# Attention: the V projection beside Q and K, both value products of a pair together, the output projection behind them

## The chip, the cores and the metric

One core of a Trainium2 chip runs the whole program. The metric is the device time of one execution in microseconds, as the median of several runs. Engines: PE is TensorE's matmul stream and PEld its weight loads, DVE is VectorE, ACT is ScalarE, POOL is GpSimd, SP is SyncE.

## The reference, cut to what matters

The program is four residual blocks: softmax attention, a mixture of experts, linear attention with an MLP, and the experts again. The change lies in the first block alone: x is (8, 512, 128), 16 heads of 64, causal.

```python
k = jnp.einsum('ahe,bce->bach', W_K, x)
q = jnp.einsum('ahe,bce->bach', W_Q, x)
v = jnp.einsum('ahe,bce->bach', W_V, x)
scores = jnp.einsum('bach,baCh->bacC', k, q)
masked = jnp.tril(scores) - 10000000000.0 * (1.0 - mask)
attn = jax.nn.softmax(masked / np.sqrt(d_head), axis=-1)
z = jnp.einsum('bach,bacC->baCh', v, attn)
out = jnp.einsum('ef,bcf->bce', W_O, z.transpose(0, 2, 1, 3).reshape(b, seq, -1))
```

The softmax runs over the query index C for each key index c, so the sums that divide the weights belong to keys, and the kernel scales the rows of V by their reciprocals instead of scaling the weights.

## The kernel before, in words

**Tiling.** A row is one batch element: 512 tokens in four tiles of 128. `each_row` (L440) runs rows 0 and 1, a loop of two passes over two rows each, and rows 6 and 7. A row has eight pairs of heads, g = 0 to 7, and each pair two halves, n = 2g and 2g+1. A half takes two of the four key tiles for both heads of the pair: a big and a small one, which are 512 and 128 columns wide in an even half and 384 and 256 in an odd one.

**PE in one half** (`row`, L1114). `scores` (L1069) makes 12 matmuls: three products (hi·hi, hi·lo, lo·hi) for each of two heads, big tile then small tile. The two heads use rows 0 to 63 and 64 to 127 of the array. In an even half `project_Q` (L1050) and `project_K` (L1055) of the next pair follow, three matmuls of 512 columns each, into `bankQ` and `bankK`. In an odd half the side work of the row stands there (transposes of the next row's normalised input at n = 5, `AHEAD_TR`; those of the last row's router at n = 9; router logits at n = 11; ranks at n = 15) and then `project_V` (L1061): six matmuls of 256 columns into `bankK` too, half of a quarter of V, where a quarter is four heads for all tokens. Each half ends in `PV(b, n-2)` (L1088), the value product of the half before last: eight matmul instructions into `bankZ`, the two heads in columns 0 to 63 and 64 to 127 of the array. In even halves `out_of(b, g-2)` (L1103) follows, eight instructions with all rows and columns.

**What follows PE.** DVE masks each of the four score tiles of a half and takes its maximum (L1307), in the order big, big, small, small, and inverts the sums of the half before (L1284). In an even half, after its four masks, it makes `Q_lo` and `K_lo` (L1274, L1279) from the banks and the copies that ACT has rounded. At the ends of some halves stand other DVE steps: statistics of the next row (n = 0), the residual `x_add` (n = 3), statistics of the last row for the router (n = 4, `route_stats`), the low part of the transposed next row (n = 5, `ahead.dve_low`), normalisation (n = 7), the router's steps (n = 11, 12, 13, 15). ACT runs the four exponentials of a half in the same order (L1225, k = 0 to 3). In an even half it copies `Q_hi` behind k = 0 (L1197) and `K_hi` behind k = 1 (L1201). In an odd half it copies V behind k = 1 (`evac_V`, L1203, L1208) and after k = 3 copies the finished `bankZ` to `zT` (`evac_z`, L1212). POOL scales V by the inverted sums (L1367).

**Order.** All queues run in the order written. What ties `bankK` together: `project_K` waits at L1057 until the V before it has been copied (`v_ready`), and `project_V` waits at L1150 until the K before it has been split (`k_ready`).

```python
pe.wait_ge(v_ready, START + b * PAIRS + g + 1)                     # project_K, L1057
pe.wait_ge(k_ready, START + b * PAIRS + g + (2 if ahead_too else 1))  # before project_V, L1150
```

## Time and profile before

| | us |
|---|---|
| median of 3 runs | 1605.3 (1599.21 to 1610.66) |
| the profiled execution | 1615.78 |
| its span | 1614.0 |
| PE busy in the span | 1394.6 (86%) |
| DVE, ACT, POOL busy | 847.5, 799.1, 567.8 |

The softmax attention runs from about 39 to 599 us of the span. PE's busy time is the union of its instructions, whose ends are modelled: overlapping matmuls count once, and a full PE row says that PE always had an instruction under way, not that its array was full. The start of one matmul to the start of the next is the firmer reading, and the text below uses starts. A wait is put down to the semaphore that came last. The granted clock is given as a share of 2.4 GHz, so that 0.50 is the lower of its two levels (1.2 GHz).

### The profile page before, as it was taken

How to read it: one execution, taken by the hardware profiler on the slowest of the kernel's cores; microseconds unless marked ns; L12 is line 12 of the kernel's file. 1: busy time of each engine (PE TensorE's matmuls, PEld its weight loads, DVE VectorE, ACT ScalarE, POOL GpSimd, SP SyncE). 2: the span in 40 equal slices, each digit the busy share in tenths (PEclk: the TensorE clock that was granted, in tenths of full speed). 3: DMA queues.
4: the chain of work that ended last, by engine and by line, in shares of the span. 5: the costliest groups of instructions: out<-in, count | busy, mean ns of one | idle time of the engine just before them, and what ended most of it. 6: DMA issues, size and time to landing. Idle time of an engine off the chain costs nothing. (4 is left out here: it accounts for less than half of the span.)

```text
span 1614.0 us, 31820 instructions
## 1 busy us (share of the span) xinstructions
PE 1394.6 (86%) x8877; PEld 1028.3 (64%) x8877; DVE 847.5 (53%) x3486; ACT 799.1 (50%) x2397; POOL 567.8 (35%) x902
## 2 busy tenths in 40 slices
PE   2899999999999975999759999999997877479990
PEld 2666666666666653888637767777675545268880
DVE  2567777676777753333343544435442676523344
ACT  1678777777777751344324444444443333234440
POOL 1112233242332332344313333233332477734440
PEclk7899999999999996999879999999998997789995
DMA  9000000000000001122110000000000000222225
GB/s 282 1 1 2 6 10 8 10 12 8 12 8 8 11 18 44 54 65 61 51 52 1 14 13 13 13 0 13 0 0 0 11 31 27 55 57 64 64 63 161
DMA packets 67751, 53.36 MB, mean 33 GB/s; under 512 B 7341, under 2 KB 60506, under 8 KB 67642
## 3 DMA queue, kind: packets, MB, share of 16 engines
q1 hardware_dynamic: 51840, 30.98, 7.3%
q0 software_dynamic: 8896, 17.84, 3.3%
q10 hardware_dynamic: 6906, 3.26, 0.8%
q8 instruction: 47, 0.77, 0.2%
q14 instruction: 62, 0.51, 0.1%
HBM read 30.00 MB, written 22.05 MB: 32 GB/s over the span
## 5 line engine op out<-in xcount | busy, mean ns | idle before, releaser
L1225 ACT ACTIVATE prob<-prob,negmax 128x512 f32<-128x512 f32 (+3 forms) x512 | 282.9, 555 | 122.2 <-DVE negmax L1307 122.2
L1307 DVE CUSTOM_DVE_ANT_0 prob<-bank,mask 128x512 f32<-128x512 f32 (+3 forms) x512 | 227.0, 480 | 109.2 <-PE bank L1082 108.6
L1367 POOL TENSOR_TENSOR Vs<-Vh_sb,rinv 128x256 f32<-128x256 f32 x128 | 78.0, 610 | 387.3 <-DVE rinv L1284 387.3
L975 POOL DMA_INDIRECT expert_out<-f_x_yb,f_x_to x142 | 136.1, 958 | 194.8 <-DVE f_x_yb L961 154.1
L1095 PE MATMUL bank<-prob,Vs 128*64 128x512 f32 (+3 forms) x1024 | 166.1, 445 | 2.8 <-ACT zT L1214 2.8
L1693 ACT ACTIVATE junk<-bank 128x128 f32<-128x128 f32 x256 | 67.4, 278 | 180.0 <-PE bank L1602 135.0
L654 POOL DMA_INDIRECT expert_in<-f_xn,f_slot x128 | 126.6, 989 | 43.1 <-issue 31.3
L899 PE MATMUL bank<-f_x_xbT,W_sb 128*128 128x256 f32 x568 | 138.1, 387 | 1.3 <-DVE f_x_xbT L935 1.3
L1095 PEld LDWEIGHTS bank<-prob,Vs 128*64 128x64 f32 x1024 | 62.1, 136 | 93.7 <-issue 81.9
L921 ACT ACTIVATE f_x_hid<-bank,cols 128x256 f32<-128x256 f32 x144 | 63.8, 474 | 107.4 <-PE bank L899 107.4
L899 PEld LDWEIGHTS bank<-f_x_xbT,W_sb 128*128 128x128 f32 x568 | 104.7, 194 | 13.8 <-DVE f_x_xbT L935 2.1
L921 ACT ACTIVATE prob<-bank,cols 128x256 f32<-128x256 f32 x140 | 62.0, 474 | 98.6 <-PE bank L899 98.6
L1731 POOL TENSOR_TENSOR ms<-ss,per_dim 128x4 f32<-128x4 f32 x64 | 14.7, 230 | 266.7 <-ACT junk L1693 266.7
L959 DVE CAST f_x_to<-f_x_this_to 128x1 int32<-128x1 f32 x142 | 21.8, 154 | 163.9 <-DMA expert_out<-f_x_yb,f_x_to 92.2
L1769 DVE TENSOR_TENSOR AT_sb<-bank,keep 128x512 f32<-128x512 f32 x64 | 44.2, 691 | 113.1 <-PE bank L1584 112.3
L1225 ACT ACTIVATION_READ_ACCUMULATOR prob<-prob,negmax 128x1 f32 x512 | 97.5, 190 | 0.0
L1082 PE MATMUL bank<-Q_hi,K_hi 64*128 64x512 f32 (+3 forms) x512 | 92.7, 359 | 3.5 <-issue 1.9
L1599 PEld LDWEIGHTS bank<-V_sb,AT_sb 128*128 128x128 f32 x512 | 78.7, 191 | 21.3 <-issue 19.1
L1599 PE MATMUL bank<-V_sb,AT_sb 128*128 128x128 f32 x512 | 91.0, 275 | 0.0
L1082 PE MATMUL bank<-Q_lo,K_hi 64*128 64x512 f32 (+3 forms) x512 | 82.8, 320 | 0.0
L1082 PE MATMUL bank<-Q_hi,K_lo 64*128 64x512 f32 (+3 forms) x512 | 82.8, 320 | 0.0
L907 PE MATMUL bank<-W_sb,f_x_hid 128*128 128x128 f32 x576 | 74.3, 283 | 4.2 <-DVE f_x_yb L961 1.7
(254 smaller groups left out, 3319.3 us busy)
## 6 DMA issues: line engine op xcount, KB each, us to landing
f_x_xb<-expert_in SPq DMA_DIRECT2D x73, 130.0 KB, 2.3
b_crows<-expert_out SPq DMA_DIRECT2D x18, 256.0 KB, 3.0
c_crows<-expert_out SPq DMA_DIRECT2D x16, 256.0 KB, 5.0
expert_out<-f_x_yb,f_x_to POOLq DMA_INDIRECT x142
x_sb<-in_L_attn_a_x_dram SPq DMA_DIRECT2D x8, 256.0 KB, 6.8
W_sb<-in_L_ffn_W_dram SPq DMA_DIRECT2D x1, 2048.0 KB, 10.0
expert_in<-f_xn,f_slot POOLq DMA_INDIRECT x128, 2.4
out_dram<-x_sb ACTq DMA_DIRECT2D x8, 256.0 KB, 4.1
```

Source lines behind the costliest of these rows:

```text
L654: pool.indirect_dma_start(xg, bass.IndirectOffsetOnAxis(ap=self.slot[:, u, t, k:k + 1], axis=0), self.norm.xn_sb[:, u, t, :], None).then_i ...
L899: nc.tensor.matmul(self.bankH[c][:, 0:BLK], W1_sb[:, e, c * P:(c + 1) * P], self.xbT[:, :], start=True, stop=True).then_inc(self.up_done[c ...
L907: mm = nc.tensor.matmul(self.bankY[:, t * D:(t + 1) * D], self.hid[:, c, t * P:(t + 1) * P], W2_sb[:, e, c, :], start=(c == 0), stop=(c == ...
L921: nc.scalar.activation(self.hid[:, c, :], self.bankH[c][:, 0:BLK], ACT.Relu, bias=b1_col[:, e * FC + c:e * FC + c + 1]).then_inc(self.hid_ ...
L975: pool.indirect_dma_start(yg, bass.IndirectOffsetOnAxis(ap=self.to[:, t:t + 1], axis=0), self.yb[:, t, :], None).then_inc(self.stored[t], 16)
L1082: mm = nc.tensor.matmul(bankS[which][a][:, 0:width[i]], left[r, g % 2, tile], right[r, g % 2, 0:width[i]], start=(right is Q_hi and left i ...
L1095: mm = nc.tensor.matmul(bankZ[heads, 0:width[tiles_of(m)[which]]], Vs[:, m % 4, AT[which], heads], prob[:, m % 4, a, columns_of(m, which)] ...
L1225: nc.scalar.activation(mine, mine, ACT.Exp, scale=-1.0, bias=negmax[:, n % 4, t, a:a + 1], accum_out=rowsum[:, n % 4, t, a:a + 1]).then_in ...
L1307: nc.vector.tensor_tensor_reduce(out=prob[:, n % 4, a, columns_of(n, which)], in0=bankS[which][a][:, 0:width[i]], in1=mask[:, T - width[i] ...
L1367: nc.gpsimd.tensor_tensor(Vs[:, m % 4, :, :].rearrange("p t (a d) -> p t a d", a=2), V_sb[:, quarter % 2, small:big + 1:big - small, pair] ...
L1599: mm = nc.tensor.matmul(o, AT_sb[:, s % 2, m, :], V_sb[:, i, h * DB:(h + 1) * DB], start=True, stop=(i == 0))
L1693: ins = nc.scalar.activation(junk[:, r % 2, m, :], bankOo[r % 2][:, m * DB:(m + 1) * DB], ACT.Square, accum_out=ss[:, r % 2, m:m + 1])
```

## The change

In an even half, scores are followed by `project_V`, then Q and K of the next pair. V for pair g is part (g + 1) % 2 of quarter (g + 1) // 2. In an odd half, scores are followed by both value products of the pair before, then the output projection of the pair before that one, then the row's side work with its waits. On ACT `evac_V` stands behind the exponential k = 0 of the even half, ahead of `Q_hi`; the copies of the transposed inputs stand at the end of their half, behind `evac_z`. The prologue makes half of the first V instead of the whole. DVE, POOL and SP are unchanged.

```diff
@@ PE, row @@
+                    def V_of(g):
+                        return (g + 1) // 2, (g + 1) % 2
                             scores(b, n)
-                            ahead_too = g < PAIRS - 1 or not last
-                            if n % 2 == 0 and ahead_too:
+                            if n % 2 == 0:
+                                if g == PAIRS - 1 and last:
+                                    continue
+                                quarter, part = V_of(g)
+                                project_V(u if quarter < NT else 1 - u, quarter % NT, part)
...
                                     project_Q(b + 1, 1 - u, 0)
                                     project_K(b + 1, 1 - u, 0)
-                            if n % 2 == 1:
-                                if ahead_too:
-                                    pe.wait_ge(q_ready, START + b * PAIRS + g + 2)
-                                if n == AHEAD_TR and not last:
-                                    ahead.pe_transpose(pe, b + 1, 1 - u)
...
-                                quarter = g // 2 + 1
-                                if quarter < NT or not last:
-                                    pe.wait_ge(k_ready, START + b * PAIRS + g + (2 if ahead_too else 1))
-                                    project_V(u if quarter < NT else 1 - u, quarter % NT, g % 2)
-                            if n >= 2:
+                                continue
+                            if g >= 1:
+                                PV(b, n - 3)
                                 PV(b, n - 2)
                             elif not first:
-                                PV(b - 1, HALVES + n - 2)
-                            if n % 2 == 0 and n >= 4:
-                                out_of(b, n // 2 - 2)
-                            elif n % 2 == 0 and not first:
-                                out_of(b - 1, PAIRS + n // 2 - 2)
+                                PV(b - 1, HALVES - 2)
+                                PV(b - 1, HALVES - 1)
+                            if g >= 2:
+                                out_of(b, g - 2)
+                            elif not first:
+                                out_of(b - 1, PAIRS + g - 2)
+                            if n == AHEAD_TR and not last:
+                                pe.wait_ge(q_ready, START + b * PAIRS + g + 2)
+                                ahead.pe_transpose(pe, b + 1, 1 - u)
...
@@ PE, before and after the rows @@
+                    project_V(0, 0, 0)
+                    project_Q(0, 0, 0)
+                    project_K(0, 0, 0)
                     each_row(pe, row)
                     PV(B - 1, HALVES - 2)
+                    PV(B - 1, HALVES - 1)
                     out_of(B - 1, PAIRS - 2)
-                    PV(B - 1, HALVES - 1)
                     out_of(B - 1, PAIRS - 1)
@@ ACT, row: inside the loop over the exponentials k @@
+                                if n % 2 == 0 and ahead_too and k == 0:
+                                    quarter, part = (g + 1) // 2, (g + 1) % 2
+                                    if quarter < NT:
+                                        evac_V(b, quarter, part)
+                                    else:
+                                        evac_V(b + 1, 0, part)
                                 if n % 2 == 0 and ahead_too and k < 2:
                                     evac = (evac_Q, evac_K)[k]
...
-                                if n == AHEAD_TR and k == 0 and not last:
-                                    ahead.act_evacuate(act, b + 1, 1 - u, xnT_ready)
-                                if n == ROUTE_TR and k == 0 and not first:
-                                    route.norm.act_evacuate(act, b - 1, 1 - u, route.xnT_ready)
-                                if n % 2 == 1 and k == 1:
...
                             if n % 2 == 1 and n >= 3:
                                 evac_z(b, (n - 3) // 2)
...
+                            if n == AHEAD_TR and not last:
+                                ahead.act_evacuate(act, b + 1, 1 - u, xnT_ready)
+                            if n == ROUTE_TR and not first:
+                                route.norm.act_evacuate(act, b - 1, 1 - u, route.xnT_ready)
+                            if n == ROUTE_LOGITS and not first:
+                                route.act_exp(act, b - 1, 1 - u)
```

## Rows read from the trace of the kernel before

**Rows 1.** Waits, 180 to 390 us: who waited for whom, us, times, longest.

```profile
PE bank L1082 <- issue: 1.9, 1, 1.9
```

**Rows 2.** PE's timeline, one pair: start us, us, engine line op out<-in xcount.

```profile
249.95 0.50 PE L1082 MATMUL bank<-Q_hi,K_hi 64*128 64x512 f32 x2
...
250.52 0.39 PE L1082 MATMUL bank<-Q_hi,K_lo 64*128 64x512 f32 x2
...
250.81 0.27 PE L1082 MATMUL bank<-Q_lo,K_hi 64*128 64x128 f32 x2
250.92 0.27 PE L1082 MATMUL bank<-Q_hi,K_lo 64*128 64x128 f32 x2
251.13 0.50 PE L432 MATMUL bank<-a_xnT_hi,A_hi 128*128 128x512 f32 x1
251.47 0.41 PE L433 MATMUL bank<-a_xnT_lo,A_hi 128*128 128x512 f32 x1
...
251.94 0.40 PE L432 MATMUL bank<-a_xnT_hi,Wv_hi 128*128 128x512 f32 x1
...
252.72 1.30 PE L1095 MATMUL bank<-prob,Vs 128*64 128x512 f32 x8
...
255.04 0.44 PE L1082 MATMUL bank<-Q_hi,K_hi 64*128 64x384 f32 x2
...
256.11 0.39 PE L432 MATMUL bank<-WVT_hi,a_xnT_hi 128*128 128x256 f32 x1
...
257.02 1.30 PE L1095 MATMUL bank<-prob,Vs 128*64 128x384 f32 x8
258.25 0.50 PE L1082 MATMUL bank<-Q_hi,K_hi 64*128 64x512 f32 x2
```

**Rows 3.** DVE's timeline in the same pair, same columns; idle time before in brackets.

```profile
251.11 0.69 DVE L1307 CUSTOM_DVE_ANT_0 prob<-bank,mask 128x512 f32<-128x512 f32 x1 [0.81 <-PE bank L1082]
...
254.36 0.69 DVE L1279 TENSOR_TENSOR K_lo<-bank,K_hi 128x512 fp32r<-128x512 f32 x1 [0.50 <-ACT K_hi L1201]
254.97 0.86 DVE L319 BATCH_NORM_STATS2 a_bn<-x_sb 128x6 f32 x4
...
256.31 0.56 DVE L1307 CUSTOM_DVE_ANT_0 prob<-bank,mask 128x384 f32<-128x384 f32 x1
```

**Rows 4.** ACT's timeline in the same pair, same columns.

```profile
251.84 0.72 ACT L1225 ACTIVATE prob<-prob,negmax 128x512 f32<-128x512 f32 x1 [0.38 <-DVE negmax L1307]
...
252.56 0.58 ACT L1197 ACTIVATE Q_hi<-bank 128x512 fp32r<-128x512 f32 x1
...
253.04 0.71 ACT L1225 ACTIVATE prob<-prob,negmax 128x512 f32<-128x512 f32 x1
...
253.75 0.58 ACT L1201 ACTIVATE K_hi<-bank 128x512 fp32r<-128x512 f32 x1
...
256.92 0.62 ACT L1225 ACTIVATE prob<-prob,negmax 128x384 f32<-128x384 f32 x1 [1.82 <-DVE negmax L1307]
```

**Rows 5.** Timeline of the stage's start, where PE waits for a copy of V.

```profile
45.08 0.60 ACT L1208 ACTIVATE Vh_sb<-bank 128x512 f32<-128x512 f32 x1 [2.46 <-PE bank L434]
45.73 0.58 PE L432 MATMUL bank<-WVT_hi,a_xnT_hi 128*128 128x256 f32 x1 [0.69 <-ACT Vh_sb L1208]
```

**Rows 6.** Groups of ACT by form, 180 to 390 us: xcount | busy us, mean ns | idle before.

```profile
L1225 ACT ACTIVATE prob<-prob,negmax 128x384 f32<-128x384 f32 x50 | 30.4, 610 | 40.3 <-DVE negmax L1307 40.3
L1225 ACT ACTIVATE prob<-prob,negmax 128x256 f32<-128x256 f32 x49 | 24.3, 498 | 0.0
```

**Rows 7.** PE's timeline, the side work of half 5: transposes, then V.

```profile
204.56 0.66 PE L412 MATMUL bank<-ident,a_xn 128*128 128x128 f32 x4
204.97 0.36 PE L432 MATMUL bank<-WVT_hi,a_xnT_hi 128*128 128x256 f32 x1
```

**Rows 8.** Stretches: us, busy us by engine (instructions), granted clock, DMA share, GB/s.

```profile
53.00:56.00 3.00, 1.05 (x8) 0.88 (x8) 2.85 (x15) 1.24 (x6) 0.00 (x0) 1.00 0.03 8
320.00:330.00 10.00, 9.95 (x62) 7.14 (x64) 6.13 (x28) 5.13 (x16) 2.69 (x5) 0.83 0.04 12
```

More of the change, by code:

```diff
@@ L1161, in _ @@
+                            if n == ROUTE_LOGITS and not first:
+                                pe.wait_ge(q_ready, START + b * PAIRS + g + 2)
+                                route.pe_logits(pe, b - 1, 1 - u)
+                            if n == ROUTE_RANK and not first:
+                                pe.wait_ge(q_ready, START + b * PAIRS + g + (1 if last else 2))
+                                route.pe_rank(pe, b - 1, 1 - u)
                     ahead.pe_transpose(pe, 0, 0)
@@ L1163, in _ @@
                     pe.wait_ge(ahead.lo_ready, START + 1)
-                    for part in range(2):
-                        if part == 0:
-                            project_Q(0, 0, 0)
-                            matmul3(bankK[:, :], WKT_hi[:, 0, :], WKT_lo[:, 0, :], ahead.hi[:, 0, :],
-                                    ahead.lo[:, 0, :]).then_inc(k_done, 1)
-                            pe.wait_ge(k_ready, START + 1)
-                        else:
-                            pe.wait_ge(v_ready, START + 1)
-                        project_V(0, 0, part)
+                    project_V(0, 0, 0)
+                    project_Q(0, 0, 0)
+                    project_K(0, 0, 0)
                     each_row(pe, row)
                     PV(B - 1, HALVES - 2)
+                    PV(B - 1, HALVES - 1)
                     out_of(B - 1, PAIRS - 2)
-                    PV(B - 1, HALVES - 1)
                     out_of(B - 1, PAIRS - 1)
@@ L1232, in row @@
                                         evac(b + 1, 0)
-                                if n == AHEAD_TR and k == 0 and not last:
-                                    ahead.act_evacuate(act, b + 1, 1 - u, xnT_ready)
-                                if n == ROUTE_TR and k == 0 and not first:
-                                    route.norm.act_evacuate(act, b - 1, 1 - u, route.xnT_ready)
-                                if n % 2 == 1 and k == 1:
-                                    quarter = g // 2 + 1
-                                    if quarter < NT:
-                                        evac_V(b, quarter, g % 2)
-                                    elif not last:
-                                        evac_V(b + 1, 0, g % 2)
-                            if n == ROUTE_LOGITS and not first:
-                                route.act_exp(act, b - 1, 1 - u)
                             if n % 2 == 1 and n >= 3:
@@ L1248, in row @@
                                 evac_z(b - 1, PAIRS - 1)
+                            if n == AHEAD_TR and not last:
+                                ahead.act_evacuate(act, b + 1, 1 - u, xnT_ready)
+                            if n == ROUTE_TR and not first:
+                                route.norm.act_evacuate(act, b - 1, 1 - u, route.xnT_ready)
+                            if n == ROUTE_LOGITS and not first:
+                                route.act_exp(act, b - 1, 1 - u)
+                    evac_V(0, 0, 0)
                     evac_Q(0, 0)
                     evac_K(0, 0)
-                    evac_V(0, 0, 0)
-                    evac_V(0, 0, 1)
                     each_row(act, row)
```

8 lines of the change are left out of this document (2 added, 6 removed).

## The prediction

> **What bounds the kernel now.** The page's 40 slices come first: between about 40 and 600 us PE is full at full clock, DVE and ACT are not. The view of waits then says how full: from 180 to 390 us, 210 us of three rows, PE itself waited once, 1.9 us [rows 1]. The reader is to see that the only engine without slack in the attention is PE, so that every microsecond taken from its order of work shortens the stage, and every wait put into it lengthens the stage. PE's timeline of one pair shows where its time goes, start to start [rows 2]: scores of the even half 1.18, Q 0.81, K 0.78, value product and output projection 2.32 together, scores of the odd half 1.07, V 0.91, value product 1.23. The sum is 8.30 us, of which the output projection is 2.32 - 1.23 = 1.09. There are 64 such pairs; DVE's and ACT's timelines of the same pair show what hangs behind PE's scores and where these engines idle [rows 3, 4].
>
> **The change: what it removes.** PE's blocks use three layouts of the array: scores by 64 rows, value products by 64 columns, everything else whole. Inside a block the last small score matmuls start 0.11 apart, but Q starts 0.21 behind the last of them: 0.10 late. Q's second matmul starts 0.34 behind its first, where the next steps average (251.94 - 251.47) / 2 = 0.235: another 0.10 [rows 2]. So a change of layout costs about 0.20. Before, a pair changes layout seven times: scores, QK, value, out, scores, V, value, and back to scores. After: scores, VQK, scores, value twice, out, and back: five. V going straight into Q saves the end of one change and the start of the next, 0.20. One value product behind another saves the other. How much its own start costs no single row above shows, so its saving lies between 0 and 0.20; I take 0.15, nearer the layout change that the rows show. A pair then needs 8.30 - 0.35 = 7.95 us of PE. Without any wait that is worth 62 x 0.35 = 22 us (the pairs at both edges of the stage are taken apart below).
>
> **What it adds.** V and K share `bankK`, and K of the next pair waits for `v_ready`. Before, V was written half a pair earlier and its copy was long done. Now K comes one Q behind V. The copy of V stands on ACT behind the first exponential of the same half. Behind that chain the time counts from the start of the even scores [rows 2 to 5]:
>
> - scores to the first mask: 251.11 - 249.95 = 1.16; DVE was idle for 0.81 before it, so this is latency of PE's work, not a queue.
> - mask to exponential: 251.84 - 251.11 = 0.73, ACT idle before it. Now at 1.89.
> - exponential to the copy behind it: 252.56 - 251.84 = 0.72. The copy of V would start at 2.61. V itself is done on PE before that.
> - copy to PE: 45.73 - 45.08 = 0.65 at the stage's start, where PE waited for just this copy. K may start at 3.26.
>
> PE is there earlier: scores 1.18, V 0.91 - 0.10, Q 0.81 - 0.10, so at 2.70. It waits 0.56 us, and K, whose weights were held back, starts as a block does behind a change of layout: 0.78 + 0.10. The odd scores begin at 4.14, the value products at 5.21, the output projection at 5.21 + 2 x 1.23 - 0.15 = 7.52, and the next pair at 8.61. That is 0.31 more than 8.30. The wait does not depend on how full DVE and ACT are: it is a chain of latencies inside one half, and Q alone (0.71) is the cover between V and K. For 60 ordinary pairs: +18.6 us. Bounds: with no restart cost 0.10 less, with nothing saved between value products 0.15 more, so +12 to +28.
>
> What is late next: `K_hi`. The third matmul of K starts at 3.26 + 0.34 + 0.23 = 3.83, is seen 0.59 later (as 250.52 by the mask at 251.11) at 4.42, `K_lo` 0.61 behind that, and 0.61 later, at 5.64, DVE begins the masks of the odd half. ACT begins its exponentials 256.92 - 256.31 = 0.61 behind, runs them in 2 x 0.61 + 2 x 0.50 = 2.22 [rows 6], then `evac_z` (0.48, as 252.56 to 253.04) and is free at 8.95. The next exponential is due at 8.61 + 1.89 = 10.50. So 1.55 us of slack remain on ACT, and the extra wait does not feed itself.
>
> **The steps that are moved.** Side work of a row now stands behind the output projection on PE and at the end of the half on ACT. Once per row this does not fit. In half 4 DVE also runs `route_stats`, the same eight instructions as in the pair shown (254.97 to 256.31: 1.34). ACT is then free at 8.95 + 1.34 = 10.29 after half 5 and only there copies the transposed input of the next row; 0.61 later DVE may make its low part, 0.61 more and at 11.51 DVE is free for the masks of half 6. The transposes add 0.41 to PE [rows 7], so the first mask of half 6 was due at 8.61 + 0.41 + 1.16 = 10.18. It comes 1.33 late, and with it the exponential, the copy of V and K. Rows 1 to 6: 8.0 us; row 0 has no `route_stats` (0.3); row 7 has no next row. The router's steps in halves 7, 11, 12, 13 and 15 and `x_add` fall into the idle time of DVE: its four odd masks take less than ACT's exponentials, and their queue has to be empty only at 8.61 + 1.16 = 9.77. I cost them at nothing; if that cover is gone, each adds its own overlap once per row, a few tenths. POOL's scaled V is wanted one PE block later than before, so it costs nothing either.
>
> **Edges.** The start loses one wait of 0.69 and half of V [rows 5], which moves into pair 0, where PE waited for others anyway; the end orders the last products differently. I take -3, between 0 and -5.
>
> **Sum.** 18.6 + 8.3 - 3 = +24 us on the profiled execution: 1615.8 becomes about 1640. That execution stood 0.65% above the median, so against the median of the runs I say 1605.3 + 24 = 1629.
>
> **A rule against the change.** The Trainium skill, "Perfetto Trace Analysis", section "Matmuls", says that independent groups of matmuls should rotate through different PSUM banks, so that the evacuation of one overlaps the next group's matmuls. V and K in one bank with one block between them go against it; the chain above agrees [rows 2 to 5]. With the rule followed the pairs would give -22 in place of +18.6.
>
> **The rivals.**
>
> *The bank is free in time.* Then two layout changes less are all there is: -22 - 3, about 1580. For it: PE is the bound and the order is what costs. Against: the 1.16 + 0.73 + 0.72 + 0.65 are latencies with idle engines before them. It decides at 2.70: the copy would have to start 0.56 us sooner, ahead of the exponential. Chance 0.09. That the change does nothing is no case: it takes out layout changes and puts in a wait in each pair.
>
> *The wait is there but smaller, and half 6 is not late.* Without restart cost and without the 8.3: 12.4 - 3 = +9, about 1614. For it: weight loads may run ahead of the wait. Against: the semaphore stands on K's first load. Chance 0.27, up to 1621.
>
> *The forecast,* wait of about 0.56 and late half 6: 1622 to 1640. Chance 0.44.
>
> *The slack does not hold.* Side steps pile onto the chain in more pairs than half 6, one to two tenths more per pair on average: +40 to +55, 1645 to 1660. For it: each late mask now reaches PE in the same half, while before half a pair lay between. Chance 0.16.
>
> *The clock falls.* PE now has a hole in every pair, 1.9 us long in half 6. Rows: over 53 to 56 us PE was busy for 1.05 of 3.00 us and the granted clock stayed at 1.00, the level of 2.4 GHz; over 320 to 330 us, behind the one hole of 1.9 us, it was 0.83 [rows 1, 8], part of the stretch at 1.2 GHz. Six holes of that length could cost some us, inside the range; a fall in every pair would take a stage of 560 us up by 100 us or more, 1700 and beyond. The Trainium skill, "TensorE: Matmul & The Clock Gate", section "A second HAM failure mode: psum-queue depth-cycling", tells of short idles between groups that made the clock swing. The first of the two rows speaks against it for holes of half a microsecond. Chance 0.04.
>
> **How the numbers follow.** The likeliest case gives 1629. The range leaves out the clock, a little under half of the piled-up case and the free bank, and reaches to the lower end of the smaller wait: 1606 to 1651. One per cent, about what can be told from no change, is 16 us. Faster by over 1% (below 1589) is the free bank: 0.09. Within 1% (to 1621) is the smaller wait: 0.27. Slower is the rest: 0.64.
>
> **What would show it.** Right: in the view of waits PE's first K matmul (L432) waits for ACT's copy of V (L1208) in nearly every pair, about 0.5 us; V runs into Q at PE's block pace; a pair takes 8.6 us, the pair at half 6 about 1.3 more than that with its transposes. Wrong: the pair takes 7.95 and no such wait is listed (free bank), PE waits for masks or `Vs` instead (pile-up), or the granted clock of the stage leaves 1.00.

## The result, and the profile after

The changed kernel is slower: 1632.9 us (median of 10 runs, 1625.7 to 1640.1) beside 1606.0 us for the kernel before (10 runs, 1599.2 to 1610.7). The ratio is 1.017, with a 95% interval of 1.0144 to 1.0196. The forecast was 1629 us, +24 us on a median of 1605.3; measured are 1632.9 - 1606.0 = +26.8 us. The profiled execution took 1632.9 us too, with a span of 1631.2 us.

The view of waits of the changed kernel, 180 to 390 us, columns as in [rows 1] (total us, times, longest us):

```profile
PEld bank L432 <- ACT Vh_sb L1208: 22.4, 23, 2.3
...
PE bank L432 <- ACT Vh_sb L1208: 12.3, 23, 1.9
...
DVE a_xnT_lo L427 <- ACT a_xnT_hi L422: 6.3, 3, 2.1
```

Before, PE itself waited once in these 210 us [rows 1]. Now its first K matmul waits in 23 pairs of the stretch for ACT's copy of V, 12.3 / 23 = 0.53 us on average, and the weight load ahead of it 22.4 / 23 = 0.97 us. Over the whole attention it is 61 times. The third row is once per row of the batch, and belongs to half 6 below.

PE's timeline, first around half 6 of row 2 (it begins at 214.64), then one whole pair of the same row (from 242.80 to 251.41):

```profile
214.11 0.60 PE L412 MATMUL bank<-ident,a_xn 128*128 128x128 f32 x4
214.64 0.50 PE L1082 MATMUL bank<-Q_hi,K_hi 64*128 64x512 f32 x2
...
217.15 0.47 PE L432 MATMUL bank<-a_xnT_hi,A_hi 128*128 128x512 f32 x1 [0.35 <-DVE a_xnT_lo L427]
...
219.00 0.49 PE L432 MATMUL bank<-a_xnT_hi,Wv_hi 128*128 128x512 f32 x1 [0.91 <-ACT Vh_sb L1208]
...
242.80 0.50 PE L1082 MATMUL bank<-Q_hi,K_hi 64*128 64x512 f32 x2
...
243.77 0.28 PE L1082 MATMUL bank<-Q_hi,K_lo 64*128 64x128 f32 x2
243.97 0.39 PE L432 MATMUL bank<-WVT_hi,a_xnT_hi 128*128 128x256 f32 x1
...
244.79 0.39 PE L432 MATMUL bank<-a_xnT_hi,A_hi 128*128 128x512 f32 x1
...
245.25 0.40 PE L434 MATMUL bank<-a_xnT_hi,A_lo 128*128 128x512 f32 x1
246.03 0.50 PE L432 MATMUL bank<-a_xnT_hi,Wv_hi 128*128 128x512 f32 x1 [0.39 <-ACT Vh_sb L1208]
...
246.94 0.44 PE L1082 MATMUL bank<-Q_hi,K_hi 64*128 64x384 f32 x2
...
248.02 2.38 PE L1095 MATMUL bank<-prob,Vs 128*64 128x512 f32 x16
250.32 1.16 PE L1108 MATMUL bank<-WOT_sb,zT 128*128 128x128 f32 x8
251.41 0.50 PE L1082 MATMUL bank<-Q_hi,K_hi 64*128 64x512 f32 x2
```

Start to start, the pair reads: scores 1.17, V 0.82, Q with the wait 1.24, K 0.91, odd scores 1.08, both value products 2.30, output projection 1.09. That is 8.61 us, where [rows 2] gave 8.30. The last step of Q stands at 245.25, and K begins 0.78 later, where a step of such a block takes 0.23: 0.55 us are lost there. V runs into Q at block pace, and the two value products take 2.30 in place of twice 1.23.

DVE's timeline at the same two places (idle time in brackets, readout rows of the masks left out):

```profile
216.31 0.69 DVE L427 TENSOR_TENSOR a_xnT_lo<-bank,a_xnT_hi 128x512 fp32r<-128x512 f32 x1 [2.09 <-ACT a_xnT_hi L422]
216.92 0.68 DVE L1306 CUSTOM_DVE_ANT_0 prob<-bank,mask 128x512 f32<-128x512 f32 x1
...
243.94 0.69 DVE L1306 CUSTOM_DVE_ANT_0 prob<-bank,mask 128x512 f32<-128x512 f32 x1 [0.40 <-PE bank L1082]
```

ACT's timeline at the same two places:

```profile
215.23 0.58 ACT L1214 ACTIVATE zT<-bank 128x512 f32<-128x512 f32 x1
215.70 0.58 ACT L422 ACTIVATE a_xnT_hi<-bank 128x512 fp32r<-128x512 f32 x1
217.65 0.72 ACT L1225 ACTIVATE prob<-prob,negmax 128x512 f32<-128x512 f32 x1 [1.36 <-DVE negmax L1306]
...
218.37 0.58 ACT L1208 ACTIVATE Vh_sb<-bank 128x512 f32<-128x512 f32 x1
...
244.68 0.72 ACT L1225 ACTIVATE prob<-prob,negmax 128x512 f32<-128x512 f32 x1 [0.87 <-DVE negmax L1306]
...
245.40 0.57 ACT L1208 ACTIVATE Vh_sb<-bank 128x512 f32<-128x512 f32 x1
```

The ordinary pair shows the chain link by link: scores at 242.80, mask 1.14 later, exponential 0.74 behind that, copy of V 0.72, K 0.63. Together 3.23 us; the forecast had made 3.26 of four rows of the kernel before [rows 3 to 5]. At half 6 the mask that is due at 214.64 + 1.14 = 215.78 comes at 216.92, 1.14 late, behind DVE's low part of the next row's input, which waits for ACT's copy of it (215.70), which now stands behind `evac_z`.

Stretches of the changed kernel (us; then busy us of PE, PEld, DVE, ACT, POOL with instructions; granted clock; DMA share; GB/s):

```profile
56.00:62.00 6.00, 6.00 (x34) 4.69 (x30) 2.97 (x11) 4.12 (x12) 1.22 (x2) 0.58 0.00 0
...
110.00:250.00 140.00, 131.91 (x970) 89.72 (x971) 94.77 (x421) 104.08 (x317) 36.05 (x61) 1.00 0.02 5
```

and of the kernel before:

```profile
56.00:62.00 6.00, 5.70 (x43) 3.90 (x44) 4.56 (x18) 5.54 (x20) 2.41 (x4) 1.00 0.00 0
...
110.00:250.00 140.00, 140.00 (x1035) 96.86 (x1034) 101.44 (x453) 108.63 (x336) 37.28 (x63) 1.00 0.02 5
```

In the steady part PE lost 8.1 of 140 us to waits, at a granted clock of 1.00 in both kernels. The first pairs of row 0 are another matter; the section on the forecast comes back to them.

From PE's first projection to its first transposes behind the attention, the stage took 609.61 - 39.08 = 570.53 us before and 636.88 - 38.88 = 598.00 us after: +27.5 us, close to the 26.8 of the medians. The two spans differ by 17.2 us only: the rest of the program, which the change does not touch, took 10.3 us longer in the profiled execution of the kernel before.

### The profile page after: what moved, and what is told of

Its sections match the earlier page's. It is cut to its first block and busy times, and to the rows that moved or that the text cites. A ratio compares the mean times of both kernels' runs of the same rounds, so it can differ in the third digit from the quotient of the medians.

```text
span 1631.2 us, 31782 instructions
## 1 busy us (share of the span) xinstructions
PE 1379.3 (85%) x8877; PEld 1017.5 (62%) x8877; DVE 841.6 (52%) x3486; ACT 800.9 (49%) x2397; POOL 567.3 (35%) x902
## 3 DMA queue, kind: packets, MB, share of 16 engines
q10 hardware_dynamic: 6906, 3.26, 0.8%
## 5 line engine op out<-in xcount | busy, mean ns | idle before, releaser
L1095 PE MATMUL bank<-prob,Vs 128*64 128x512 f32 (+3 forms) x1024 | 152.2, 439 | 0.7 <-POOL Vs L1366 0.7
L1108 PEld LDWEIGHTS bank<-WOT_sb,zT 128*128 128x128 f32 x512 | 61.9, 191 | 24.2 <-issue 24.2
```

What stands on the lines that cost most here:

```text
L1095: mm = nc.tensor.matmul(bankZ[heads, 0:width[tiles_of(m)[which]]], Vs[:, m % 4, AT[which], heads], prob[:, m % 4, a, columns_of(m, which)] ...
L1108: mm = nc.tensor.matmul(bankO[:, i * D:(i + 1) * D], zT[:, g % 2, i * P:(i + 1) * P], WOT_sb[:, g, :], start=(g == 0 and i == 0), stop=(g ...
```

## The experiments

The theory: an ordinary pair of the changed kernel is 8.60 = 7.95 + 0.65, where 7.95 is PE's work with two changes of layout less than before, and 0.65 is the wait for ACT's copy of V in the shared `bankK`, with its restart. The rivals: PE's pace itself is worse in the new order; or the wait only makes visible what DVE or ACT would cost anyway.

In the table, the ratio is to the kernel before, run beside it; "pair" is the time of an ordinary pair, from scores to scores; "row 6" the time from the first scores of row 6 to those of row 7. The side work of a row makes some pairs longer. They are counted from 0, so pair 3 holds halves 6 and 7. Pair times are taken from one profiled execution of each kernel.

| kernel | ratio, 95% interval | pair, us | row 6, us |
|---|---|---|---|
| before | 1 | 8.29 | 68.14 |
| changed | 1.017 (1.0144 to 1.0196) | 8.60 | 71.87 |
| V behind the value products | 0.992 (0.9892 to 0.9947) | 7.97 | 65.78 |
| copy of V ahead of the exponential | 1.0037 (1.0011 to 1.0062) | 8.20 | 68.61 |
| V part alone | 1.0337 (1.0304 to 1.0369) | 8.80 | 75.20 |
| odd scores between Q and K | 1.017 (1.0128 to 1.0212) | 8.13 | 71.17 |
| second copy of V | 1.0362 (1.0319 to 1.0405) | 9.09 | 75.82 |
| transposes early | 1.0127 (1.0095 to 1.0158) | 8.62 | 71.00 |
| V in the bank of z | 1.0046 (1.0022 to 1.007) | 7.94 | 69.34 |
| V in the bank of z, transposes early | 1.004 (1.0019 to 1.0061) | 7.94 | 68.91 |
| the same, z copied sooner | 0.99 (0.9868 to 0.9931) | 7.94 | 65.99 |
| V behind the value products, transposes behind V | 0.9946 (0.9924 to 0.9969) | 7.97 | 66.98 |
| V ahead of the value products | 1.0419 (1.0387 to 1.0451) | 9.45 | 77.12 |

### V behind the value products

The changed kernel, with V taken out of the even half. The order of the halves becomes scores, Q, K and scores, value twice, V, out. V is the same part as before the change, made behind the value products of its half; ACT's copy of it has until the next K, behind the output projection, the even scores and Q. Half 5's transposes and their copy stand where they stood before the change.

```diff
@@ PE, row @@
-                                quarter, part = V_of(g)
-                                project_V(u if quarter < NT else 1 - u, quarter % NT, part)
...
+                            if n == AHEAD_TR and not last:
+                                pe.wait_ge(q_ready, START + b * PAIRS + g + 2)
+                                ahead.pe_transpose(pe, b + 1, 1 - u)
                             if g >= 1:
                                 PV(b, n - 3)
...
+                            quarter = g // 2 + 1
+                            if quarter < NT or not last:
+                                pe.wait_ge(k_ready, START + b * PAIRS + g + (2 if g < PAIRS - 1 or not last else 1))
+                                project_V(u if quarter < NT else 1 - u, quarter % NT, g % 2)
                             if g >= 2:
                                 out_of(b, g - 2)
@@ ACT, row: behind the loop over k @@
+                            if n % 2 == 1:
+                                quarter = g // 2 + 1
+                                if quarter < NT:
+                                    evac_V(b, quarter, g % 2)
...
                             if n % 2 == 1 and n >= 3:
                                 evac_z(b, (n - 3) // 2)
```

> The changed kernel, but V is made in the odd half, between the second value product and the output projection, and copied on ACT behind the odd half's exponentials; the transposes of half 5 and their copy stand where they stood before. Theory (K waits for the copy of V, 0.56 + 0.10 us in a pair; a change of array layout costs 0.20): the wait is gone and the two saved layout changes stay, V runs into the output projection without one; an ordinary pair takes 7.95 us against 8.29 before and 8.60 changed, the whole about 1606 - 22 = 1584. Rival A (two value products in a row or the moved output projection are what costs): the pair stays near 8.6, about 1630. Rival B (layout changes saved are worth nothing, only the wait counts): the pair is 8.3, about 1606.

PE's timeline of one pair:

```profile
251.21 0.50 PE L1082 MATMUL bank<-Q_hi,K_hi 64*128 64x512 f32 x2
...
252.39 0.50 PE L432 MATMUL bank<-a_xnT_hi,A_hi 128*128 128x512 f32 x1
...
254.05 0.44 PE L1082 MATMUL bank<-Q_hi,K_hi 64*128 64x384 f32 x2
...
255.12 2.37 PE L1095 MATMUL bank<-prob,Vs 128*64 128x512 f32 x16
257.43 0.39 PE L432 MATMUL bank<-WVT_hi,a_xnT_hi 128*128 128x256 f32 x1
...
258.25 1.06 PE L1108 MATMUL bank<-WOT_sb,zT 128*128 128x128 f32 x8
259.23 0.50 PE L1082 MATMUL bank<-Q_hi,K_hi 64*128 64x512 f32 x2
```

An ordinary pair takes 7.97 us, as the sum of 7.95 had it. The pace of PE in an order with five layouts is as the forecast said, and both rivals fall. The pair printed, pair 1 of row 3, takes 8.02. The whole gains less than expected (0.992, when 1584 us had been written down): the transposes of pair 2, which I had put between scores and value products, are an island there with a change of layout on each side (pair 2 takes 8.73 where one with the same four transposes beside V takes 8.40, the last experiment but one), and in pair 7 the copy of V comes a few tenths too late behind DVE's side work. This version beats both kernels, the one before by 0.8% (0.5 to 1.1).

### Copy of V ahead of the exponential

```diff
@@ ACT, row: inside the loop over the exponentials k @@
+                                if n % 2 == 0 and ahead_too and k == 0:
+                                    quarter, part = (g + 1) // 2, (g + 1) % 2
+                                    if quarter < NT:
+                                        evac_V(b, quarter, part)
...
                                 t = AT[which]
                                 act.wait_ge(masked, START + b * 64 + 4 * n + k + 1)
...
-                                if n % 2 == 0 and ahead_too and k == 0:
-                                    quarter, part = (g + 1) // 2, (g + 1) % 2
...
```

> The changed kernel, with one thing moved: ACT copies V ahead of the first exponential of the even half instead of behind it. Theory: V is seen done on PE about 2.35 us behind the start of the even scores, the copy starts then instead of at 2.6, K may start at 3.0 instead of 3.26, so 0.26 less in each pair: 8.34, the whole about 1633 - 16 = 1617; the exponentials come later and nothing waits for them. Rival (K does not wait for the exponential's place in ACT's queue but for the bank as such, or the exponentials themselves set the pair): 8.6 or more, 1633 or more.

The pair falls from 8.60 to 8.20, where 8.34 was expected, and the whole to 1.0037. In an ordinary pair of row 0 the copy starts 99.27 - 97.08 = 2.19 us behind the scores and K at 2.84, both 0.16 sooner than I had reckoned. A changed place of one instruction on ACT, with PE's order untouched, takes back most of the loss. A wait is left, 9.6 us in 21 pairs of 180 to 390 us, on the weight load: even first in its queue, the copy of V has only Q as its cover.

### V part alone

The kernel before, with V beside Q and K and its copy as in the changed kernel; value products and output projection stay where they were.

```diff
@@ PE, row, against the kernel before @@
                             if n % 2 == 0 and ahead_too:
+                                quarter, part = (g + 1) // 2, (g + 1) % 2
+                                project_V(u if quarter < NT else 1 - u, quarter % NT, part)
...
-                                quarter = g // 2 + 1
-                                if quarter < NT or not last:
-                                    pe.wait_ge(k_ready, START + b * PAIRS + g + (2 if ahead_too else 1))
-                                    project_V(u if quarter < NT else 1 - u, quarter % NT, g % 2)
```

> The kernel before, with the V part of the change alone: V beside Q and K in the even half, its copy behind the first exponential; value products and output projection stay apart as before. Theory: one layout change less (-0.20), the wait and restart of K (+0.66), so a pair of 8.75 against 8.29, the whole about 1606 + 28 - 3 = 1631, no better than the whole change. Rival A (the value products together and the moved side work are what made the change slower): 8.1 to 8.3 in a pair, 1595 to 1606.

The ordinary pair, 8.80, is about as expected (8.75). The whole is not: 1.0337, 30 us more than I had written down. The loss stands in the pairs with side work: pair 2 takes 10.19 (before: 8.69), pair 4 10.62 (8.69), pair 5 9.86 (9.18). DVE's timeline around half 8 of row 2:

```profile
225.34 0.56 DVE L1298 CUSTOM_DVE_ANT_0 prob<-bank,mask 128x384 f32<-128x384 f32 x1 [1.85 <-PE bank L1082]
...
227.06 1.11 DVE L388 TENSOR_SCALAR f_xn<-x_sb,f_mv,f_power 128x128 f32 x4
228.09 1.11 DVE L396 TENSOR_SCALAR x_sb<-x_sb,f_power  x4
229.12 0.68 DVE L1298 CUSTOM_DVE_ANT_0 prob<-bank,mask 128x512 f32<-128x512 f32 x1
```

and PE's, where K then waits:

```profile
231.19 0.50 PE L432 MATMUL bank<-a_xnT_hi,Wv_hi 128*128 128x512 f32 x1 [1.68 <-ACT Vh_sb L1200]
```

The even scores started at 226.66, so their mask was due at 226.66 + 1.16 = 227.82 and came at 229.12, behind two steps of the router's normalisation. In this kernel a value product and the output projection stand between K and the odd scores, and only one value product behind them: DVE gets the odd masks late and the next even ones soon after. In the changed kernel both products and the output projection, 3.39 us, follow the odd scores and give DVE time for its side work. So the products together seem to be worth more than their one change of layout: they leave DVE's side work covered. That is read from the queues and not isolated by a run, for the two kernels also differ in where the router's side work stands. For pair 2 the place of the transposes is not the reason: with them in the same place, and the products together, it takes 9.19 ("Transposes early").

One pair stands out: pair 4 of row 7 takes 12.26. The granted clock was 0.56 from 609 to 611 us there, behind a stretch of 2.00 us (607 to 609) in which PE was busy for 0.81.

### Odd scores between Q and K

The changed kernel, with the odd scores between Q and K, so that Q and scores cover the copy of V; `evac_K` moves to k = 3, and the transposes of half 5 stand ahead of K.

```diff
@@ PE, row @@
                                     project_Q(b, u, g + 1)
-                                    project_K(b, u, g + 1)
...
                                 continue
+                            if n == AHEAD_TR and not last:
...
+                            if g < PAIRS - 1:
+                                project_K(b, u, g + 1)
...
                             if g >= 1:
                                 PV(b, n - 3)
```

> The changed kernel, with the odd half's scores between Q and K, K's copy on ACT behind the even half's last exponential, and the transposes of half 5 ahead of K. Theory: the scores (1.07 us) cover the copy of V, K starts at 3.9 us with the copy done at 3.26, the wait is gone for one more layout change (+0.20): a pair of 8.15, the whole about 1606 - 9 - 3 = 1594. Rival (the pair is bound by the chain of K, its split and the odd masks, not by K's wait): K being later, the pair is 8.6 or longer, 1633 or more.

The wait is gone and the ordinary pair is 8.13 (8.15 expected), but the whole is 1.017, as the changed kernel's (1633 us, where 1594 was expected): in row 6, pairs 0, 2, 4 and 6 take 8.8, 10.0, 9.7 and 8.8. PE's timeline of row 2 at the end of pair 6:

```profile
249.58 0.50 PE L1082 MATMUL bank<-Q_hi,K_hi 64*128 64x512 f32 x2 [0.78 <-DVE negmax L1308]
```

and DVE's:

```profile
246.24 0.69 DVE L1280 TENSOR_TENSOR K_lo<-bank,K_hi 128x512 fp32r<-128x512 f32 x1 [1.26 <-ACT K_hi L1203]
...
248.48 0.56 DVE L1308 CUSTOM_DVE_ANT_0 prob<-bank,mask 128x384 f32<-128x384 f32 x1
```

K is later, so `K_lo` is later (246.24); DVE's router steps stand behind it in its queue (246.85 to 248.4), and the odd masks behind those. The next even scores need the banks of these masks and wait 0.78 us. This is the rival "the slack does not hold", met in another kernel: a cover taken for V was DVE's slack.

### Second copy of V

The cause doubled. `bankK` is copied once into a tile that nobody reads, then to its place.

```diff
@@ ACT, evac_V @@
+                        nc.scalar.activation(padding[:, :].rearrange("p (t d) -> p t d", t=2),
+                                             bankK[:, :].rearrange("p (t d) -> p t d", t=2),
+                                             ACT.Copy)
                         nc.scalar.activation(V_sb[:, quarter % 2, 2 * part:2 * part + 2, :],
```

> The changed kernel with one more copy of V on ACT: bankK is first copied to a tile that nobody reads, then to its own place (0.48 us each), so that K is released 0.48 later and nothing else is touched. Theory (the chain of latencies through ACT's copy sets when K may start, with no slack left): the wait of PE for the copy doubles from about 0.5 to about 1.0 us in each pair, an ordinary pair goes from 8.60 to 9.08, the whole by 61 x 0.48 = 29 us to about 1662. Rival (PE's wait is only another form of time that ACT or DVE would cost anyway, and their slack takes up a short copy): pair under 8.75, whole under 1642.

Waits, 180 to 390 us:

```profile
PEld bank L432 <- ACT Vh_sb L1212: 30.7, 22, 1.8
...
PE bank L432 <- ACT Vh_sb L1212: 20.9, 22, 1.4
```

PE's wait is 20.9 / 22 = 0.95 us in place of 0.53, the pair 9.09 in place of 8.60. The whole rose by (1.0362 - 1.017) x 1606 = 31 us, where 29 was expected. 0.48 us more on ACT come out as 0.49 us in an ordinary pair: there is no slack in this chain, although ACT, busy for 104 of 140 us in the changed kernel, is idle for 2.2 us of each pair. Two pairs lost more: pair 3 of rows 2 and 5 took 11.67 and 11.68 where that of the other rows from 1 to 6 took 10.15 to 10.23. In row 2 PE had holes of 0.37 and 1.39 us, was busy for 0.61 of the 2.00 us from 226 to 228, and the granted clock behind them was 0.50 (228 to 230 us), the level of 1.2 GHz.

### Transposes early

The changed kernel, with half 5's transposes behind the odd scores and their copy behind k = 0, as before the change.

```diff
@@ PE, row @@
+                            if n == AHEAD_TR and not last:
+                                pe.wait_ge(q_ready, START + b * PAIRS + g + 2)
+                                ahead.pe_transpose(pe, b + 1, 1 - u)
                             if g >= 1:
                                 PV(b, n - 3)
@@ ACT, row @@
+                                if n == AHEAD_TR and k == 0 and not last:
+                                    ahead.act_evacuate(act, b + 1, 1 - u, xnT_ready)
```

> The changed kernel with the side work of half 5 put back where it was: transposes directly behind the odd scores, their copy on ACT behind the first exponential of the half. Theory (half 6 is late because that copy stands at the end of half 5 on ACT, and DVE's low part behind it): the pair of half 6 falls from 9.7 to 8.6, the pair with the transposes grows from 9.05 to about 9.25 (one layout change more), ordinary pairs stay at 8.60; sum -5 us, about 1628. Rival (half 6 is late because DVE's eight statistics instructions of half 4 push all that follows, wherever the copy stands): the pair of half 6 stays above 9.3, whole 1633 or more.

PE's timeline, first scores of pair 3 and of pair 4 of row 2:

```profile
212.58 0.50 PE L1082 MATMUL bank<-Q_hi,K_hi 64*128 64x512 f32 x2
...
221.19 0.50 PE L1082 MATMUL bank<-Q_hi,K_hi 64*128 64x512 f32 x2
```

Pair 3 takes 8.61 us in place of 9.73, pair 2 9.19 in place of 9.05; the whole falls by (1.017 - 1.0127) x 1606 = 7 us, where 5 was expected; the two intervals just overlap, so the pairs are the firmer reading. Half 6 was late because of the place of that copy.

### V in the bank of z

The shared bank taken away: V goes to `bankZ`, which is empty between `evac_z` and the next value products. K waits for nothing; V waits for the `evac_z` that ends the half before it, the value products for V's copy. The second kernel has the early transposes too.

```diff
@@ PE @@
-                        pe.wait_ge(v_ready, START + b * PAIRS + g + 1)
                         matmul3(bankK[:, :], WKT_hi[:, g, :], WKT_lo[:, g, :], ahead.hi[:, u, :],
...
-                            mm = matmul3(bankK[:, t * 256:(t + 1) * 256], ahead.hi[:, u, tile], ahead.lo[:, u, tile],
+                            mm = matmul3(bankZ[:, t * 256:(t + 1) * 256], ahead.hi[:, u, tile], ahead.lo[:, u, tile],
...
                                 quarter, part = V_of(g)
+                                if g >= 1 or not first:
+                                    pe.wait_ge(zT_ready, START + b * PAIRS + g - 1)
...
+                            if g >= 1 or not first:
+                                pe.wait_ge(v_ready, START + b * PAIRS + g + (2 if g < PAIRS - 1 or not last else 1))
                             if g >= 1:
                                 PV(b, n - 3)
```

> The changed kernel with one thing altered: V is written to the bank of the value products (bankZ), which is empty between the copy of z and the next value products; K no longer waits for ACT's copy of V, the value products do, 3 us later. Theory (the shared bank is the whole loss of the ordinary pair, and five layouts are worth 0.35): no wait in front of K, ordinary pair 7.95, whole 1633 - 61 x 0.65 = about 1594; pairs with side work of DVE may keep some tenths more, which would give up to 1602. Rival (the order itself is slow: the wait moves to the scores or to the value products): pair 8.3 or more, whole 1610 or more.

> Both of the last two together. Theory: the losses are separate, ordinary pair 7.95 and half 6 in time as well, about 5 us under V in the other bank alone: 1589. Rival (with shorter pairs DVE's and ACT's slack is used up, so that the early transposes only shift the lateness): no gain over V in the other bank alone.

The ordinary pair is 7.94 with no wait in it: in this order the shared bank is the whole 0.65. The rule named in the prediction (the Trainium skill, "Perfetto Trace Analysis", section "Matmuls": rotate independent groups of matmuls through banks) agrees with that. The wholes missed what I expected: 1.0046 and 1.004, medians of 1616.8 and 1615.8 us where 1594 to 1602 and 1589 had been written down. The early transposes gained nothing that can be told from noise, as the rival of the second expectation had it. Pairs 1, 3 and 7 take 9.1, 9.2 and 9.2 (9.1, 9.0 and 9.2 with early transposes). PE's timeline in pair 1 of row 2, first kernel:

```profile
191.66 0.38 PE L432 MATMUL bank<-WVT_hi,a_xnT_hi 128*128 128x256 f32 x1 [1.02 <-ACT zT L1217]
```

and ACT's:

```profile
191.03 0.57 ACT L1217 ACTIVATE zT<-bank 128x512 f32<-128x512 f32 x1
```

I had traded one shared bank for another. In these pairs DVE's side work makes the odd masks late, the exponentials and behind them `evac_z` with them, and V waits for the bank.

### The same, z copied sooner

```diff
@@ ACT, row: inside the loop over k, for odd halves; taken from behind the loop @@
+                                if k == 1:
+                                    if n % 2 == 1 and n >= 3:
+                                        evac_z(b, (n - 3) // 2)
```

> V in the bank of the value products, transposes early, and now ACT's copy of z behind the second exponential of the odd half in place of behind the fourth. Theory (what V in that bank still lost stands in three pairs of a row, 1, 3 and 7 counted from 0, where DVE's side work makes the odd masks late, the copy of z stands behind them on ACT and V waits for it by about 1 us): these pairs fall from 9.1, 9.0 and 9.2 to about 8.1, 8.3 and 8.3, ordinary ones stay at 7.94; a row of 69.1 becomes 66.4, the whole 1616 - 19 = about 1597. Rival (ACT, now idle before the earlier copy, ends later and delays the next even half): ordinary pairs above 8.2, whole not below 1610.

Pairs 1, 3 and 7 fall to 8.1, 8.0 and 8.2, row 6 to 65.99, the ordinary pair stays at 7.94, and the whole is 0.99, 1595.2 us beside 1611.1 (1597 expected). With V beside Q and K, both value products together and the output projection behind them, that is every part of the change in place, the kernel beats the one before by 1% (0.7 to 1.3).

### V behind the value products, transposes behind V

The first experiment's kernel with half 5's transposes between V and the output projection, whose layout they share; their copy on ACT stands behind that of V.

```diff
@@ PE, row, against the first experiment @@
-                            if n == AHEAD_TR and not last:
...
                             if g >= 1:
                                 PV(b, n - 3)
...
                                 project_V(u if quarter < NT else 1 - u, quarter % NT, g % 2)
+                            if n == AHEAD_TR and not last:
+                                pe.wait_ge(q_ready, START + b * PAIRS + g + 2)
+                                ahead.pe_transpose(pe, b + 1, 1 - u)
```

> V behind the value products as in the first experiment, but half 5's transposes between V and the output projection, whose layout they share, with their copy on ACT behind that of V. Theory (two blocks less of a layout change cost 0.35 there): pair 2 from 8.70 to 8.38, all else unchanged, whole 1594 - 2.4 = about 1591. Rival (the later copy of the transposed input makes half 6 late, as in the changed kernel): pair 3 above 8.4, whole 1596 or more.

Pair 2 falls from 8.73 to 8.40, as expected: two changes of layout less, 0.33 us. But pair 3 rises from 7.95 to 9.47 (row 2), and the whole is 1602 us where 1591 was expected. DVE's timeline at half 6 of row 2:

```profile
204.21 0.69 DVE L427 TENSOR_TENSOR a_xnT_lo<-bank,a_xnT_hi 128x512 fp32r<-128x512 f32 x1 [2.09 <-ACT a_xnT_hi L422]
```

and PE's:

```profile
205.04 0.47 PE L432 MATMUL bank<-a_xnT_hi,A_hi 128*128 128x512 f32 x1 [1.45 <-DVE a_xnT_lo L427]
```

The rival came true. Four transposes had been placed for PE's sake where their copy is too late for DVE; the lateness of half 6 appears again in an order that has no wait for V.

### V ahead of the value products

The first experiment's kernel with V ahead of the two value products, its copy behind the second exponential: one change of layout more, nothing else, as I thought.

```diff
@@ PE, row, against the first experiment @@
+                            if quarter < NT or not last:
+                                pe.wait_ge(k_ready, START + b * PAIRS + g + (2 if g < PAIRS - 1 or not last else 1))
+                                project_V(u if quarter < NT else 1 - u, quarter % NT, g % 2)
                             if g >= 1:
                                 PV(b, n - 3)
...
-                                project_V(u if quarter < NT else 1 - u, quarter % NT, g % 2)
```

> The first experiment's kernel with V moved from behind the two value products to ahead of them (its copy behind the second exponential, as before the change): the same work, but six layout changes in a pair in place of five, and no wait in it. Theory (a layout change costs 0.20): ordinary pair 7.97 + 0.20 = 8.17, whole 1594 + 12 - 2 = about 1604. Rivals: a change costs 0.05 (the 0.33 found came from the products being together): 8.02, whole 1597; or V there delays the products' inputs: 8.3.

None of the three: the pair takes 9.45 and the whole 1.0419, 1679 us where 1604 was expected. PE's timeline, last odd scores and V:

```profile
248.01 0.28 PE L1082 MATMUL bank<-Q_hi,K_lo 64*128 64x256 f32 x2
249.52 0.38 PE L432 MATMUL bank<-WVT_hi,a_xnT_hi 128*128 128x256 f32 x1 [1.23 <-DVE K_lo L1283]
```

and DVE's:

```profile
248.78 0.69 DVE L1283 TENSOR_TENSOR K_lo<-bank,K_hi 128x512 fp32r<-128x512 f32 x1 [0.49 <-ACT K_hi L1205]
```

It is the same bank from its other side: V overwrites K, and waits until DVE has made `K_lo` of it. Before the change a value product, the output projection and the odd scores lay between K and V (256.11 - 252.72 = 3.39 us in [rows 2]), here only the scores (about 1.07). The wait is 249.52 - 248.01 = 1.51 where scores run into V in 0.20 (243.97 - 243.77 in the changed kernel): 1.31 us. The pair without it is 9.45 - 1.31 = 8.14, so the one change of layout more costs 8.14 - 7.97 = 0.17 us.

Beside the kernel before, this one leaves V where it was and moves the value products, the output projection and the router's side work: it is nearly the other half of the change alone. So each half alone (1.0337 and 1.0419) is slower than both together (1.017).

## Why the prediction was right, point by point

**What bounds the kernel.** Right. In all kernels a steady pair is the sum of PE's blocks and of the waits put between them, and such a wait came out in full: 0.48 us more on ACT gave 0.49 us per pair.

**Two changes of layout less, 0.35 us in a pair.** Right: 8.29 - 7.97 = 0.32 and 8.29 - 7.94 = 0.35 where no wait hides it. The cost of one change was taken as 0.20; the runs give 0.17 and, in pair 2, 0.33 / 2. The 0.15 for the products' own start was of the right size: two products together take 2.30, which is 0.16 under 2 x 1.23.

**K waits for ACT's copy of V.** Right, link by link: 3.23 us for 3.26, wait 0.55 for 0.56, pair 8.61 for 8.61. That it is this copy and no other thing is shown twice: with a second copy the pair lengthens by the copy, and with V in another bank the wait vanishes and the pair is 7.94.

**Half 6.** Right in mechanism, a little large in size: pair 3 takes 9.73, that is 1.13 over an ordinary one where the forecast said 1.33. In the forecast ACT was free for the copy 10.29 us after the pair's start; in the trace it was so at 215.70 - 205.59 = 10.11 (the pair's scores began at 205.59), and the masks after were due where I had put them. The early transposes removed it.

**Side work at nothing.** Nearly right for the changed kernel: pairs 2, 4, 5 and 7 rose by 0.36, 0.34, 0.22 and 0.34 in row 2, about the 0.31 of an ordinary pair; pair 0 rose by 0.46. What a row costs beyond eight ordinary pairs went from 68.14 - 8 x 8.29 = 1.8 us to 71.93 - 8 x 8.60 = 3.1 in row 2, and half 6 is 1.1 of the difference. But the expectations of two experiments were wrong for the same assumption, by 30 and 39 us: in V part alone and in odd scores between Q and K the same DVE steps were no longer covered (75.12 - 8 x 8.80 = 4.7 and 71.63 - 8 x 8.13 = 6.6 us a row). The forecast named the cover (DVE's queue has to be empty at 9.77) and its price in the changed kernel; I did not work it out again for the other orders.

**Edges.** Wrong in size: -3, and about 0 in the trace. The start did lose about what I took for it, 47.31 - 44.56 - (39.08 - 38.88) = 2.55 us from the first projection to the first scores, and the end some 0.4. But pairs 0 and 1 of row 0 took 9.97 and 9.76 us, before 8.59 and 7.61: 3.5 us more, where two ordinary terms are 0.6. Between 56 and 62 us the granted clock was 0.58, before 1.00, so part of that stretch was at the level of 1.2 GHz. In the kernel with early transposes, which has the same order up to pair 2, it was 0.77 there and these pairs took 7.86 and 8.44: 3.4 us less. So most of the miss belongs to the execution; whether the change has a part in the lower clock is open.

**The sum.** 18.6 + 8.3 - 3 = +24 against +27.5 in the traced stage: the edges 3 us too low, the late pair 3 1.4 us too high (6.9 in all), and 2 us in what stood at nothing: three more ordinary pairs (0.9) and side work (1.1). That the sum comes so near is in part luck, for these errors have different signs and the start depends on the execution. (In the smaller rival 60 x 0.21 is 12.6 where the prediction has 12.4; nothing hangs on it.)

**The rivals.** The bank is not free in time, the wait is not smaller, the slack held. The clock did not fall in the steady part either: with a hole of half a microsecond in each pair, and longer ones in pair 3, the granted clock of the changed kernel was 1.00 from 110 to 250 and from 250 to 550 us, the level of 2.4 GHz. The Trainium skill, "TensorE: Matmul & The Clock Gate", section "A second HAM failure mode: psum-queue depth-cycling", tells of a clock that swings when PE idles shortly between groups; no steady row of the changed kernel agrees with that. But this rival was not far off: in experiments with longer holes the clock did fall in single pairs, at a price of about 1.5 us each (second copy of V, pair 3 of rows 2 and 5; V part alone, pair 4 of row 7).

## What to carry to other kernels

When a reordering lets two results share a bank, write out the chain from the first one's last matmul through every queue to the wait of the second, with the latencies of the trace, and compare it with the PE blocks that lie between: here K came 246.03 - 244.79 = 1.24 us behind the end of V on PE, Q covered 0.69 of it, and the 0.55 us of wait with the restart behind it cost 0.65 us per pair and turned a gain of 1% into a loss of 1.7%. Do it for both directions and for every bank that a repair touches, as V in the bank of z and V behind the odd scores made new waits, of 1.0 us in some pairs and of 1.3 us in an ordinary one. And work out an order's slack on the other engines anew for each order: the same side work of a row cost 1.8 us before, 3.1 in the changed kernel and 6.6 in one that had its wait cured at DVE's expense.

## What the runs showed that I had not expected

The start of the stage differs between executions of the same order, and the granted clock with it. From 44 to 50 us it was 0.50 in the changed kernel and 0.91 in the one with early transposes, and pairs 0 and 1 of row 0 took 19.7 and 16.3 us. With V in the bank of z it was 0.56 in those microseconds, and 1.00 when the transposes were early too; the two pairs took 17.9 and 16.3 us. A few microseconds of such an edge belong to the execution, not to the order of the work, and a forecast of edges is not better than that.

The other is how well the price of a layout change repeats: 0.17, 0.165, 0.16 to 0.175 and 0.18 us from four places (one change between V and the value products, two around four transposes, two in each ordinary pair, and 8.13 - 7.95 for the one more when the odd scores stand between Q and K).
